# One kernel, one change: attention from each batch's own maxima, the selection applied at the division

## The edit

The first pass of scores now goes head by head, one PSUM bank and one maximum at a time, in a ring of three banks. When a batch's 24 maxima are there, they are turned, negated and written by eight small DMAs into the 49th rows of its q stacks, and its attention runs for all rows, with no mask, in the new stage `t`, one head and one bank at a time in a ring of two banks. The choice runs once, for all four batches (32 rows). Its result is read at the division: the reciprocal sums are multiplied by the 0 or 1 of the choice, and the output projection adds, for rows left out, a row made of the mean of v (`fill`). Division and projection of all four batches (`d`) follow after that, then the rest (`k`) of the four; each batch has one bank there. The division's transposes read 17 columns a head in place of 32. The centred copy of x falls away, and k is centred by a bias. Of the matmuls of ones only the six (12 instructions) at the start stay. The lists of order are new.

```diff
+QUERIES = NT * H
+UNIT = QUERIES + 1
 
...
-FFN_BANKS = ((2,), (3,), (1,), (0,))
-RING = 3
-OUT_BANKS = (7, 2)
+SCORE_RING = (0, 1, 2)
+TURNED_RING = (3, 4)
+STACK_BANKS = (5, 6)
+VALUE_BANK = 7
+DIVIDE_BANKS = (0, 1)
+REST_BANKS = (5, 6, 2, 3)
+HIDDEN_RING = (4, 7, 0)
+OUT_BANKS = (1, 5)
...
+    "PE": (
+        "a0 a0 a0 a0 a0 a0 s0 s0 s0 a0 s0 s0 s0 s0 a0 s0 s0 s0 s0 a0 s0 s0 s0 s0 a1 s0 s0 a0 s0 s0 s0 a1 s0 "
+        "s0 s0 a1 s0 a1 a1 h0 a1 s1 s1 s1 a1 t0 t0 s1 s1 s1 a1 t0 t0 s1 s1 s1 a1 t0 t0 s1 s1 s1 a2 t0 t0 t0 "
+        "s1 s1 s1 a1 t0 t0 a2 t0 t0 t0 a2 t0 t0 a2 s1 s1 s1 a2 t0 s1 t0 t0 s1 t0 s1 t0 s1 s1 t0 s1 t0 t0 a2 "
+        "t0 t0 h1 a2 t0 t0 t0 s2 s2 s2 s2 a2 t0 t1 t1 s2 s2 s2 a2 t1 t1 s2 s2 s2 a2 t1 t1 s2 s2 s2 a3 t1 t1 "
+        "t1 s2 s2 s2 a3 t1 t1 s2 s2 s2 a3 t1 s2 a3 t1 t1 s2 a3 s2 t1 s2 s2 t1 a3 t1 t1 t1 h2 s3 s3 a3 t1 t1 "
+        "s3 s3 s3 s3 a3 t1 t1 t1 s3 s3 s3 s3 a3 t1 t1 s3 s3 s3 w0 t1 s3 a3 w0 t1 t1 t2 s3 s3 s3 t1 t2 t2 t2 "
+        "t2 s3 s3 t2 t2 s3 s3 t2 t2 s3 t2 s3 t2 s3 t2 t2 t2 t2 h3 c0 t2 t2 t2 t2 t2 t2 t2 t2 t2 t2 t2 t2 t2 "
+        "t2 t3 t3 t2 t3 t3 t3 t3 t3 t3 t3 t3 t3 t3 t3 t3 t3 t3 t3 t3 t3 t3 t3 t3 t3 t3 c0 t3 t3 d0 t3 t3 t3 "
+        "d1 t3 d0 d0 d1 d2 d1 d2 k0 d3 k0 d2 d3 k1 k0 k0 k0 k2 k0 k1 k2 k0 d3 k1 k1 k1 k0 k3 k1 k0 k1 k2 k2 "
+        "k2 k1 k2 k3 k1 k0 k3 k2 k3 k3 k3 k0 k2 k0 k3 k1 k2 k0 k0 k0 k2 k0 k1 k3 k1 k3 k1 k0 k2 g0 k2 m0 k1 "
...
+            def shift(b):
+                sp.wait_ge(S["neg"], b + 1)
+                for p in range(HP):
+                    for j in range(2):
+                        sp.dma_start(stack_of(b, p, 0)[HALF * j + SHIFT:HALF * j + SHIFT + 1, 0:N].bitcast(F32),
+                                     neg[b % 2][2 * p + j:2 * p + j + 1, 0:N].bitcast(F32)).then_inc(shifts[b], 16)
+                yield
...
+            def ring_free(n):
+                n -= len(SCORE_RING)
+                if n >= 0:
+                    done, unit = divmod(n, UNIT)
+                    if unit == QUERIES:
+                        pe.wait_ge(S["neg"], done + 1)
+                    else:
+                        pe.wait_ge(A["maxed"], QUERIES * done + unit + 1)
+
...
                     pe.wait_ge(A["stack"], HP * b + p + 1)
-                    if b < CHOICES[0][1] and unit in WARM_UNITS:
-                        keep_warm(score_banks(n))
-                    for j in range(2):
-                        rows = slice(HALF * j, HALF * j + K3)
-                        last = mm(ps[0:TP, score_banks(n) + j, 0:NE], stack_of(b, p, 0)[rows, TP * t:TP * t + TP],
-                                  stack_of(b, p, 1)[rows, :], start=True, stop=True)
-                    last.then_inc(A["scores"], 1)
+                    mm(ps[0:TP, score_bank(n), 0:NE], stack_of(b, p, 0)[rows, TP * t:TP * t + TP],
+                       stack_of(b, p, 1)[rows, :], start=True, stop=True).then_inc(A["scores"], 1)
                     yield
 
-            def choose(g):
-                first, end = CHOICES[g]
-                pe.wait_ge(A["maxed"], UNITS * end)
+            def shift(b):
+                n = UNIT * b + QUERIES
+                ring_free(n)
+                pe.wait_ge(A["maxed"], QUERIES * (b + 1))
                 for t in range(NT):
-                    last = tr(ps[0:H * (end - first), choice_bank(g), TP * t:TP * t + TP],
-                              maxes[0:TP, t, first:end, :].rearrange("p b h -> p (b h)"), ident[0:TP, 0:TP])
+                    last = tr(ps[0:H, score_bank(n), TP * t:TP * t + TP], maxes[0:TP, t, b, :], ident[0:TP, 0:TP])
+                last.then_inc(S["turned"], 1)
+                yield
+
+            def choose(_):
+                pe.wait_ge(A["maxed"], QUERIES * B)
+                for t in range(NT):
+                    last = tr(ps[0:HEADS, score_bank(UNIT * B), TP * t:TP * t + TP],
+                              maxes[0:TP, t, :, :].rearrange("p b h -> p (b h)"), ident[0:TP, 0:TP])
                 last.then_inc(T["turned"], 1)
                 yield
-                for r in range(ROUNDS):
-                    if g == 0 and r >= ROUNDS - WARM_ROUNDS:
-                        pe.wait_ge(T["chain"], 2 * r)
-                        keep_warm(1)
-                    yield
+                pe.wait_ge(S["neg"], B)
+                pe.wait_ge(T["left_out"], 2)
+                for t in range(NT):
+                    last = tr(ps[0:TP, score_bank(UNIT * B + 1), HEADS * t:HEADS * t + HEADS],
+                              left_out[0:HEADS, TP * t:TP * t + TP].bitcast(F32), ident[0:HEADS, 0:HEADS])
+                last.then_inc(T["left_turned"], 1)
+                yield
+
...
+                def turned(unit):
+                    n = QUERIES * b + unit
+                    q, rest_of = divmod(unit, NT * QH)
+                    t, i = divmod(rest_of, QH)
+                    k, j = divmod(i, 2)
+                    rows = slice(HALF * j, HALF * j + SHIFT + 1)
+                    pe.wait_ge(shifts[b], 16 * H)
+                    if n >= len(TURNED_RING):
+                        pe.wait_ge(W["exp"], n - len(TURNED_RING) + 1)
+                    mm(ps[0:TP, turned_bank(n), 0:NE], stack_of(b, 2 * q + k, 1)[rows, TP * t:TP * t + TP],
+                       stack_of(b, 2 * q + k, 0)[rows, :], start=True, stop=True).then_inc(W["st"], 1)
+
+                def values(j):
                     q, t = divmod(j, NT)
-                    if u < 2 or q:
-                        pe.wait_ge(W["masked"], 2 * b + 1 + (q or u))
-                    if u >= 2:
-                        pe.wait_ge(W["exp"], n - 1)
-                    for i in range(2):
-                        rows = slice(HALF * i, HALF * i + SHIFT + 1)
-                        last = mm(ps[0:TP, turned_banks(u) + i, 0:NE], stack_of(b, 2 * q + k, 1)[rows, TP * t:TP * t + TP],
-                                  stack_of(b, 2 * q + k, 0)[rows, :], start=True, stop=True)
-                    last.then_inc(W["st"], 1)
-
...
-                    if b == 0 and j == 0:
-                        pe.wait_ge(T["rows"], 1)
-                    if b and j == 0:
-                        pe.wait_ge(W["divided"], QUADS * b - 1)
-                    if j == NT and b == B - 1:
-                        pe.wait_ge(W["divided"], QUADS * b + 1)
-                    elif j == NT and b:
-                        pe.wait_ge(W["r1"], b)
+                    if t == 0 and QUADS * b + q:
+                        pe.wait_ge(W["av_out"], QUADS * b + q)
                     for i in range(QH):
-                        last = mm(ps[32 * i:32 * i + 32, av_bank(b, q), 0:N], v4[b][0:TP, t, QH * q + i, :], ex[0:TP, j % EX, i, 0:N],
+                        last = mm(ps[32 * i:32 * i + 32, VALUE_BANK, 0:N], v4[b][0:TP, t, QH * q + i, :], ex[0:TP, (QUADS * NT * b + j) % EX, i, 0:N],
                                   start=(t == 0), stop=(t == NT - 1))
                     last.then_inc(W["av"], 1)
 
...
-                    last.then_inc(W["av_turned"], 1)
-
+            def divide(b):
+                bank = divide_bank(b)
+                narrow = ident.rearrange("p (h d) -> p h d", h=QH)[:, :, 0:1 + DK]
+                pe.wait_ge(T["chosen"], 1)
...
+                        last = mm(ps[0:TP, bank, at:at + QH * (1 + DK)], av[b][q][:, TP * t:TP * t + TP], narrow, start=True, stop=True)
...
+                    mm(o, xoT[:, TP * t:TP * t + TP], wo[:], start=True, stop=False)
+                    last = mm(o, left_out[:, TP * t:TP * t + TP], fill[:, b, :], start=False, stop=True)
...
-                    banks = FFN_BANKS[i]
-                    if f >= len(banks):
-                        pe.wait_ge(W[f"g{f - len(banks)}"], i + 1)
-                    mm(ps[:, banks[f % len(banks)], 0:N], w1[:, 128 * f:128 * f + 128], x1T[w], start=True, stop=True).then_inc(W[f"f{f}"], 1)
+                    if f:
+                        pe.wait_ge(W[f"g{f - 1}"], i + 1)
+                    mm(ps[:, X, 0:N], w1[:, 128 * f:128 * f + 128], x1T[w], start=True, stop=True).then_inc(W[f"f{f}"], 1)
...
-                    pe.wait_ge(W["exp"], UNITS * B)
+                    pe.wait_ge(W["exp"], QUERIES * B)
+                    pe.wait_ge(W["av_out"], QUADS * B)
+                    pe.wait_ge(W["r1"], B)
...
+            def shift(b):
+                if b >= 2:
+                    act.wait_ge(shifts[b - 2], 16 * H)
+                act.wait_ge(S["turned"], b + 1)
+                fn(neg[b % 2][:, 0:N], ps[0:H, score_bank(UNIT * b + QUERIES), 0:N], ACT.Copy, scale=-1.0).then_inc(S["neg"], 1)
                 yield
 
...
+                for unit in range(QUERIES):
+                    n = QUERIES * b + unit
+                    j, i = divmod(unit, QH)
+                    block_of = QUADS * NT * b + j
+                    if i == 0 and block_of >= EX:
+                        act.wait_ge(W["av"], block_of - EX + 1)
+                    act.wait_ge(W["st"], n + 1)
```

(227 more changed lines are left out.)

349 lines of the change are left out of this document (128 added, 221 removed), and 72 rows, old and new, of tables (ORDERS, W).

## The program it belongs to

```python
# one batch: N = 375 rows, C = 128, H = 8 heads of 16
qkv = x @ qkv_w + qkv_b                       # -> q, k, v per head
scores = einsum('bhnd,bhmd->bhnm', q, k) / sqrt(16)
M = max(scores, -1) - mean(scores, -1)
_, top_idx = top_k(M, int(N * 0.25))          # 93 rows of each head are chosen
attn = softmax(where(row_sel[..., None], scores, -1e9), -1)   # a row not chosen: uniform
out = einsum('bhnm,bhmd->bhnd', attn, v)
x = layernorm(x + out @ out_w + out_b)
x = layernorm(x + gelu(x @ w1 + b1) @ w2 + b2)                # 128 -> 512 -> 128
x = layernorm(elu(maxpool(conv3(x))))                          # 375 -> 188 rows
h = x + distance_attention(layernorm(x))                      # 188 x 188
out = h + moe(layernorm(h))                                   # 8 experts, 128 -> 512 -> 128, best 2 weighted
```

## Where the time went without the edit

| what | value |
|---|---|
| time, 3 runs | 303.78, 304.96, 304.96 us |
| span of the profiled execution (slowest core) | 299.9 us |
| spans of the 8 cores | 294.2 to 299.9 us |
| mean granted TensorE clock of the dies | 0.907 and 0.910 |
| TensorE busy | 270.0 us (90%) |
| VectorE busy | 169.4 us (56%) |
| ScalarE busy | 161.5 us (54%) |
| GpSimd busy | 28.0 us (9%) |
| chain that ended last | PE 76%, DVE 11%, ACT 10%, issue 2% |

### Its profile

The page is one execution under the profiler, slowest core; times in us unless marked ns, Lnnn a source line. Parts: engine busy times, 40 slices in busy tenths (PEclk is TensorE's granted clock), DMA queues, the critical chain, the costliest instruction groups (busy, mean ns, idle before and its releaser), DMA issues.

```text
span 299.9 us, 4211 instructions; the slowest of 8 cores (294.2 to 299.9 us)
## 1 busy us (share of the span) xinstructions
PE 270.0 (90%) x1456; PEld 183.0 (61%) x1456; DVE 169.4 (56%) x500; ACT 161.5 (54%) x349; POOL 28.0 (9%) x55
## 2 busy tenths in 40 slices
PE   7699999884299997899999899999999999999992
PEld 4354454542154442453464458888879989998991
DVE  1255454787995789858473744674736622541321
ACT  2642334344029585569579585857546565554550
POOL 7050010100000010210011201120100000000000
PEclk9955557795579999989999999999999999999998
DMA  4558900000000000000000004000130050003200
GB/s 106 130 148 293 262 9 0 0 4 0 0 0 0 2 0 2 0 0 3 0 0 2 1 0 88 19 0 2 9 108 3 2 105 13 0 2 35 82 2 13
DMA packets 9819, 10.84 MB, mean 36 GB/s; under 512 B 2068, under 2 KB 6408, under 8 KB 9800
## 3 DMA queue, kind: packets, MB, share of 16 engines
q1 hardware_dynamic: 9800, 10.59, 14.0%
HBM read 10.18 MB, written 0.41 MB: 35 GB/s over the span
## 4 chain that ended last, share of the span: by engine, by line
PE 76%; DVE 11%; ACT 10%; issue 2%; POOL 0%; ACTq 0%; POOLq 0%
PE ps L710 14%; PE ps L724 14%; PE ps L429 6%; PE ps L498 5%; ACT ex L809 4%; PE ps L559 4%; PE ps L609 4%; PE ps L613 4%; PE ps L542 3%; DVE maxes L1009 3%; PE ps L476 3%; PE ps L630 3%; DVE choose_work L1025 2%; DVE top_v L1021 2%; PE ps L451 2%
## 5 line engine op out<-in xcount | busy, mean ns | idle before, releaser
L1009 DVE TENSOR_REDUCE maxes<-ps 125x2 f32<-125x750 f32 x48 | 43.7, 936 | 32.4 <-PE ps L498 32.3
L913 ACT ACTIVATE moe_hidden<-ps,mb 128x188 f32<-128x188 f32 x128 | 45.6, 414 | 27.3 <-PE ps L710 27.0
L710 PE MATMUL ps<-h2nT,mw 128*128 128x188 f32 x256 | 51.5, 325 | 0.0
L724 PE MATMUL ps<-moe_hidden,mw 128*128 128x188 f32 x256 | 50.6, 323 | 0.0
L724 PEld LDWEIGHTS ps<-moe_hidden,mw 128*128 128x128 f32 x256 | 42.2, 190 | 1.3
L809 ACT ACTIVATE ex<-ps 125x750 f32<-125x750 f32 x48 | 36.2, 795 | 12.1 <-PE ps L542 11.5
L710 PEld LDWEIGHTS ps<-h2nT,mw 128*128 128x128 f32 x256 | 41.9, 190 | 0.5 <-issue 0.2
L429 PE MATMUL ps<-ones_f 128*128 128x376 f32 x38 | 22.7, 719 | 11.6 <-DVE choose_work L1025 9.4
L959 POOL TENSOR_TENSOR rstd<-veps,mhalf 94x2 f32<-94x2 f32 (+1 forms) x20 | 15.1, 756 | 183.4 <-DVE veps L1052 183.4
L1218 DVE TENSOR_TENSOR gated<-ps,gate_bc 128x188 f32<-128x188 f32 x28 | 9.9, 353 | 26.9 <-PE ps L724 26.8
L559 PE MATMUL ps<-ex,v 125*32 125x375 f32 x192 | 20.2, 494 | 0.0
(11 more groups left out here) (179 smaller groups left out, 394.7 us busy)
## 6 DMA issues: line engine op xcount, KB each, us to landing
mw<-in_W SPq DMA_DIRECT2D x1, 2048.0 KB
gate_bc<-gate_scratch SPq DMA_DIRECT2D x4, 376.0 KB, 6.0
gate_bc<-gate_scratch SPq DMA_DIRECT2D x4, 282.0 KB, 5.5
x<-in_x SPq DMA_DIRECT2D x4, 187.5 KB
w<-in_ffn_w SPq DMA_DIRECT2D x2, 256.0 KB, 4.8
mask_rows_loaded<-in_consts SPq DMA_DIRECT2D x1, 384.0 KB, 6.1
gate_bc<-gate_scratch SPq DMA_DIRECT2D x4, 94.0 KB, 4.7
out<-h SPq DMA_DIRECT2D x4, 94.0 KB
```

What stands on the lines that cost most here:

```text
L710: last = mm(ps[:, ring_bank(done), NB * k:NB * k + NB], mw1[:, e, 128 * f:128 * f + 128], h2nT[b][:], start=True, stop=True)
L724: last = mm(ps[:, output_bank(b, e), 0:NB], mw2[:, e, f, :], mh[e % 2][:, f, :], start=(f == 0), stop=(f == NF - 1))
L913: fn(mh[e % 2][:, f, :], ps[:, ring_bank(2 * done + half), NB * k:NB * k + NB], ACT.Relu, bias=mb1[:, NF * e + f:NF * e + f + 1]).then_inc ...
L1009: vv.tensor_reduce(maxes[0:TP, t, b, 2 * p:2 * p + 2], ps[0:TP, bank:bank + 2, 0:N], AX.X, ALU.max).then_inc(A["maxed"], 1)
```

## Measured

Run time went up by 19.4%.

The changed kernel takes 362.76 us (median of 4 runs, 362.6 to 363.37) against 304.37 us before (4 runs, 303.51 to 304.96): a ratio of 1.1935 with a 95% interval of 1.1893 to 1.1978, slower by 58 us. All eight cores show it (spans of 354.2 to 360.1 us), at a mean granted TensorE clock of 0.74 to 0.76 where it was about 0.91.

What follows compares the result with a forecast made beforehand. TensorE was taken to bound the kernel from about 90 us on, the gain coming ahead of it: -14 - 8 - 5 + 3 + 10 + 3 = -11, another 7 from the clock, so 305 - 18 = 287 us, range 275 to 303.

Steps and rivals of the forecast that it cites:

- The clock of the front: In the front: the half-clock stretch is shortened once attention mixes in at 40 us, giving back another 7 us.
- The way to the other side: Without fillers the clock stays at half to 100 us and falls in the rest's gaps: 312 us; chance of slower 0.11.
- Taking fillers out gives 8 us: Matmuls of ones on TensorE: 26 of 38 instructions go, at 0.7 us each, and 8 us return.
- The choice no longer stands in the way, 14 us: Batch 0's attention no longer waits for the choice at 75 to 90 us: about 14 us return.
- Shift rows: In the front: first shift rows, wanted near 30 us while weights load until 37 us, cost 3 us of wait.
- Mask work and narrower transposes give 5 us: Mask matmuls, their multiplies and narrower transposes give about 5 us.
- Single heads: In the front, heads one by one: 96 exponentials take 46 us against 36, 96 maxima 52 us against 44.
- a front paced by ScalarE: In the front: ScalarE sets the pace, near 0.85 us a head against TensorE's 0.75, costing perhaps 3 us more.
- The rest of four batches stands together: 10 us: Behind attention: serial chains of some 45 us a batch, no longer filled by attention, cost 10 us of idle TensorE.

## Afterwards

### Why the prediction was wrong

The main cause of the measured 58 us is TensorE's clock. After the change it stood at half speed (0.50, or 1.2 GHz) on the slowest core from 15 to 190 us, most of that time with TensorE full: 69.0 us busy out of 70 between 60 and 130 us. When the matmuls of 32, 48 and 49 rows read all 128 rows, with number, order and waits of the instructions unchanged, the changed kernel took 316.3 us in the run in which all cores kept a high clock (0.94 to 0.95), in place of 362.8, and the last turned score came at 134 us in place of 176. The same widening took the kernel before from 303.6 to 292.2 us. So the gap between the two shrank from 58 to 24 us, and some 34 us of it went with the clock. These runs compute other values, so a share of the data in the effect can't be excluded. The second cause is the new structure: the 24 us that are left, of which an estimate from the two mean clocks (0.941 and 0.977) puts up to 12 on the clock still.

- **The clock of the front.** I wrote that the half-clock stretch would be "shortened once attention mixes in at 40 us" and would give back 7 us. This is the step that failed. I had seen that attention ran at 1.0 from 90 us on and took it for a property of attention. There it was a mix: turned scores, values and the last batch's scores, from about 95 us on division and projection, and from about 112 us on the wide matmuls of the rest stages. In the new order its company is scores, 32-row stacking and projections, and of 70 us between 60 and 130 us only 15.4 go to values. Half clock cost the changed kernel some 46 us (362.8 against 316.3 with all of it wide), and the kernel before 11 (303.6 against 292.2). Net that is 34 us lost, where I gave 7 the other way.
- **The way to the other side.** I named half clock for want of the matmuls of ones (fillers), at 312 us. That the clock would be the trouble was right, agent and size were wrong: without its 13 fillers the kernel before took 302.3 to 303.3 us, a ratio of 0.9964, and nine put back between the scores of the changed kernel made it 371.2 us. The half clock also lasted to 190 us, not 100, and the rest's gaps cost little of it (0.96 from 190 to 246 us).
- **Taking fillers out gives 8 us.** In the kernel before it gives 1: with them out, TensorE's wait for the choice grew from 9.4 to 12.1 us and the mean clock of the cores fell from about 0.91 to 0.87.
- **The choice no longer stands in the way, 14 us.** The wait did go, but it was only 9.4 us long (9.3 in the kernel before made wide), as the matmuls of ones filled part of the stretch. The waits for shift rows took its place.
- **Shift rows (the maxima on their way into the stacks) cost 3 us, because weights are still loading.** The size held only at half clock, where TensorE had other work and waited 2.9 us; the reason didn't. The weights were in by 37 us. The wait was for eight small transfers issued one after the other, 0.77 to 0.98 us each, and 1.9 us to land: 7.9 us in all. With a high clock (all narrow matmuls made wide) there were two such waits, 12.0 us together, more than the 9.3 us for the choice.
- **Mask work and narrower transposes give 5 us.** The mask's matmuls (4.6 us) did go. But at full clock the division's 68-column products took 6.0 us where 128-column transposes took 4.3, and the rows of means added 3.6. On TensorE it is a wash or slightly worse.
- **Single heads.** I put 480 ns on one exponential and 540 on one maximum, and they took 481 and 542. That longer exponentials "cost little" holds for the instructions, not for the handshake: with the clock high TensorE waited 4.7 us for exponentials in its ring of two banks, where the kernel before, made wide too, shows no such wait. The 3 us for a front paced by ScalarE came out otherwise: ScalarE stood idle 31.2 us waiting for turned scores, behind TensorE at half clock.
- **The rest of four batches stands together: 10 us.** Idle time of TensorE between 190 and 246 us was 9.5 us (56 less 46.5), as forecast. What I didn't count is that this work had run beside attention before: the first expert matmul followed the last turned score by 2.5 us (177.5 and 175.0), and now by 77 us (253.0 and 175.7). With all matmuls wide it is still 72 us (206.4 and 133.9), so a front that ends 31 us sooner than the old one gives a kernel that ends 24 us later.

The Trainium skill, "TensorE: Matmul & The Clock Gate", section "What's actually happening", says "the default state is throttled, and activity releases the throttle" and speaks of how busy the engine has been. This case's rows agree that work releases it (a run of wide matmuls of 6.5 us took it to 1.0), and disagree if busy time alone is meant: 69.0 of 70 us busy stayed at 0.50.

What stays open: which property of the work sets the clock. Rows aren't all of it. Made wide, the changed kernel still fell to 0.50 on one core from about 120 to 153 us, where the other seven stood at 1.0 from 120 to 140 us, and stayed there with TensorE busy 18.8 of 20 us. And with the matmuls narrow, one run of instructions raised the clock for some 7 us on six of eight cores and not on the other two. It is open too why the old attention, also narrow but for its values, raises the clock from 0.50 (it did so near 93 us in the kernel before without its fillers) and the new one doesn't between 143 and 171 us, where nothing but turned scores and values is left. The share of values isn't it: 7.5 of 22 us in the old attention at full clock (90 to 112 us), 17.1 of 50 in the new one (130 to 180 us). A trace shows one difference. At half clock the old order had two runs of values starting 2.6 us apart (89.4 and 92.1 us), and the new one started most of them 3.75 us apart (162.73, 166.48, 170.24 us), with a wait for a single exponential in most rounds. The old order also had scores in between. A third bank for turned scores cut the waits and left the clock at 0.50, so the denser run isn't proven as the cause.

### What to carry to other kernels

Before moving a stage, ask what its matmuls do for the clock where they stand now, and what its new company is: full busy time at a granted clock of 0.50 is a kernel at half speed, and a clock seen in one mix isn't promised in another. Stages that fill each other's waits (here attention, and the long serial chain of the rest) were worth more together than a shorter wait at the front. Price a detour through small transfers by their count on the queue, since the issue of each one counts.

### What the runs showed that I had not expected

- A clock that falls under nearly full load: with 128-row matmuls of ones done at 51.2 us and TensorE 92% busy (5.51 of 6 us) after it, mostly on 32 to 49 rows, it was back at 0.50 by 57 us.
- The number of rows that a matmul reads hardly changes its length at a given clock (the shortest turned score took 324 ns at 49 rows and 327 ns at 128), yet with other values computed, reading 128 in place of 48, 49 and 32 made the kernel before faster by 3.8% (292.2 us against 303.6).
- A fp32 product of 68 columns isn't cheaper than a transpose of 128: at full clock it came to 48 instructions of 274 ns against 24 of 289 ns.
- The bank swap that loosened one ring by one bank tightened the other, and the kernel took 19 us more (382.1 against 362.8).
